# First edge stage of a two-layer graph network: feature scaling read from PSUM, and a new split order of the vector pairs between VectorE and GpSimd

**Profile.** The page is one execution under the profiler, slowest core; times in us unless marked ns, Lnnn a source line. Parts: engine busy times, 40 slices in busy tenths (PEclk is TensorE's granted clock), DMA queues, the critical chain, the costliest instruction groups (busy, mean ns, idle before and its releaser), DMA issues. The chain is left out here.

```text
span 5342.7 us, 76760 instructions
## 1 busy us (share of the span) xinstructions
PE 4620.6 (86%) x23237; PEld 2121.8 (40%) x23237; DVE 4011.4 (75%) x6065; ACT 1522.3 (28%) x3266; POOL 3683.3 (69%) x2051
## 2 busy tenths in 40 slices
PE   4886799999999999999999999999957777776999
PEld 3664222222222222222222222222246766674665
DVE  4886888888888888888888888888834444445887
ACT  4553011111111111111111111111056666654775
POOL 1223777777777777777777777777557777774666
PEclk9777899999999999999999999999967777787999
DMA  6886767677777767776767677777523333336886
GB/s 193 290 291 201 178 171 178 170 177 171 175 172 173 173 173 174 173 173 173 173 173 173 173 173 173 173 173 173 133 57 63 60 61 62 60 47 224 309 309 227
DMA packets 621652, 901.00 MB, mean 169 GB/s; under 512 B 211382, under 2 KB 564897, under 8 KB 621566
## 3 DMA queue, kind: packets, MB, share of 16 engines
q1 hardware_dynamic: 403663, 813.16, 53.9%
q0 software_dynamic: 214400, 85.00, 11.1%
q10 hardware_dynamic: 3503, 1.79, 0.2%
HBM read 656.85 MB, written 241.31 MB: 168 GB/s over the span
## 5 line engine op out<-in xcount | busy, mean ns | idle before, releaser
L818 POOL TENSOR_TENSOR e_duoP<-e_x_v,e_a_v 128x1000 f32<-128x1000 f32 x400 | 1067.4, 3027 | 22.6 <-PE e_ps_u L1018 21.6
L1018 PE MATMUL e_ps_u<-e_duoD,t_w_pair 128*64 128x500 f32 x3200 | 824.1, 616 | 187.8 <-DVE e_duoD L882 184.0
L874 DVE TENSOR_TENSOR e_duoD<-e_x_s,e_a_s 128x1000 f32<-128x1000 f32 x600 | 704.7, 1216 | 163.9 <-PE e_ps_u L1018 155.6
L908 DVE TENSOR_TENSOR e_prod<-e_ps_y,e_a_v 128x1500 f32<-128x1500 f32 x400 | 683.6, 1709 | 92.3 <-PE e_ps_r L1075 88.9
L810 POOL TENSOR_TENSOR e_duoP<-e_x_s,e_a_s 128x1000 f32<-128x1000 f32 x200 | 469.9, 2350 | 406.5 <-PE e_ps_u L1018 348.3
L908 DVE TENSOR_TENSOR e_prod<-e_ps_y,e_x_v 128x1500 f32<-128x1500 f32 x400 | 681.9, 1705 | 0.0
L1018 PE MATMUL e_ps_u<-e_duoP,t_w_pair 128*64 128x500 f32 x2400 | 626.8, 615 | 16.6 <-POOL e_duoP L810 16.3
L833 POOL DMA_INDIRECT x<-e_total,e_put x200 | 459.5, 2298 | 250.3 <-DMA x<-e_total,e_put 123.6
L1064 PE MATMUL e_ps_y<-e_sT,t_w_vec 64*128 64x500 f32 x1600 | 461.4, 666 | 10.6 <-DVE e_prod L908 10.5
L1075 PE MATMUL e_ps_r<-e_prod,t_sum_x 128*32 128x500 f32 x2400 | 448.9, 638 | 8.3 <-DVE e_prod L908 7.4
L882 DVE TENSOR_TENSOR e_duoD<-e_x_v,e_a_v 128x1000 f32<-128x1000 f32 x200 | 442.0, 2210 | 0.0
(11 more groups left out here) (201 smaller groups left out, 8094.6 us busy)
## 6 DMA issues: line engine op xcount, KB each, us to landing
e_a_v<-a_v SPq DMA_DIRECT2D x600, 250.0 KB
e_a_s<-a_s SPq DMA_DIRECT2D x400, 250.0 KB
e_x_v<-x_v SPq DMA_DIRECT2D x300, 250.0 KB
e_x_s<-x_s SPq DMA_DIRECT2D x200, 250.0 KB
n_pre<-agg SPq DMA_DIRECT2D x49, 768.0 KB, 6.7
n_odd<-agg_odd SPq DMA_DIRECT2D x49, 768.0 KB, 7.6
agg<-e_zero SPq DMA_DIRECT2D x200, 187.5 KB
agg_odd<-e_zero SPq DMA_DIRECT2D x200, 187.5 KB
```

What stands on the lines that cost most here:

```text
L818: nc.gpsimd.tensor_tensor(out[:, :, :], bcast(x_v[:, i, k, :], 1, 2), a_v[:, i, 2 * m:2 * m + 2, :], ALU.mult).then_inc(made_p, 1)
L874: nc.vector.tensor_tensor(out[:, :, :], bcast(x_s[:, k, :], 1, 2), a_s[:, 2 * m:2 * m + 2, :], ALU.mult).then_inc(made_d, 1)
L908: nc.vector.tensor_tensor(prod[y % 3][:, :, :], bcast(w, 1, 3), by, ALU.mult).then_inc(y_used, 1)
L1018: ins = nc.tensor.matmul(ps_u[half, 0:GE], T["w_pair"][:, first + n, :], x[:, n, :], start=(q == 0), stop=(q == len(BOTH) - 1))
```

**Old kernel.**

| what | before |
|---|---|
| median of 3 runs | 5341.33 us (5340.74 to 5355.43) |
| profiled execution: time, span | 5344.5 us, 5342.7 us |
| TensorE matmul busy | 4620.6 us (86%) |
| VectorE busy | 4011.4 us (75%) |
| GpSimd busy | 3683.3 us (69%) |
| ScalarE busy | 1522.3 us (28%) |
| mean granted TensorE clock | 0.906 |

**Reference program.**

```python
h = jnp.maximum(_layernorm(x, axis=-1), 0.0)
s = xj[:, :64]                          # xj = h[col]
v = xj[:, 64:].reshape(e, 32, 3)
m0 = s @ Wm_ss * dist * INV8 + jnp.einsum('eui,ei->eu', v, r_vec) @ Wm_vv * (INV_SQRT3 * INV_SQRT32)
m1 = (s @ Wm_sv)[:, :, None] * r_vec[:, None, :] * INV8 + jnp.einsum('eui,uw->ewi', v, Wm_vs) * dist[:, :, None] * INV_SQRT32
m0 = m0 + s @ Lm_s * INV8
m1 = m1 + jnp.einsum('eui,uw->ewi', v, Lm_v) * INV_SQRT32
...
u0 = jnp.einsum('nu,nv,uvw->nw', xs, a0, Wu_ss) * INV64 + jnp.einsum('nui,nvi,uvw->nw', xv, a1, Wu_vv) * (INV_SQRT3 * INV32)
u1 = jnp.einsum('nu,nvi,uvw->nwi', xs, a1, Wu_sv) * INV_SQRT2048 + jnp.einsum('nui,nv,uvw->nwi', xv, a0, Wu_vs) * INV_SQRT2048
```

**Patch.** VectorE's scaling reads the turned features in the PSUM banks themselves, where it read ScalarE's copies in SBUF; the scaled scalars no longer wait for the last of the four turns, only for the third, whose bank ScalarE has by then copied its first 64 rows from. ScalarE copies only those 64 rows of the third turn. In the order of the vector pairs the first two of each three are GpSimd's and the third VectorE's, where VectorE had the second of each three; the counts stay at 8 and 4. The first weighing of a group now waits for the group's spread features, which VectorE's first vector pair did ahead of it before.

```diff
-    SS, VV = "PPPPDDDDDDDDDDDD", "PDPPDPPDPPDP"
+    SS, VV = "PPPPDDDDDDDDDDDD", "PPDPPDPPDPPD"
...
                 def scale(c, b):
 
+                    turned_s, turned_v = (ps_ring[ring_bank(c, b, "turn", k)] for k in (2, 3))
+                    dve.wait_ge(attr_loaded, 64 * (c + 1))
+                    dve.wait_ge(ring_freed, ring_at(c, "turn", 2) + 1)
+                    nc.vector.tensor_tensor(hT_s[S0:2 * S0, :], turned_s[S0:2 * S0, 0:GE], dist[S0:2 * S0, :], ALU.mult)
                     dve.wait_ge(ring_freed, ring_at(c, "turn", 3) + 1)
-                    dve.wait_ge(attr_loaded, 64 * (c + 1))
-                    far_s = hT_s[S0:2 * S0, :]
-                    nc.vector.tensor_tensor(far_s, far_s, dist[S0:2 * S0, :], ALU.mult)
-                    nc.vector.tensor_tensor(far_v[:, :], hT_v[:, :], dist[0:VD, :], ALU.mult)
-                    nc.vector.tensor_tensor(dir_v[:, :], hT_v[:, :], dirs[:, :], ALU.mult).then_inc(scaled, 1)
+                    nc.vector.tensor_tensor(far_v[:, :], turned_v[0:VD, 0:GE], dist[0:VD, :], ALU.mult)
+                    nc.vector.tensor_tensor(dir_v[:, :], turned_v[0:VD, 0:GE], dirs[:, :], ALU.mult).then_inc(scaled, 1)
...
                 def weigh(c, b, y):
 
+                    if y == 0:
+                        dve.wait_ge(vector_spread, 288 * (c + 1))
                     dve.wait_ge(y_made, 16 * c + y + 1)
...
-                    out = (sT[b][0:S0, :], xT_v[:, :], hT_s[:, :], hT_v[:, :])[k]
-                    nc.scalar.copy(out, x[0:(S0, VD, 2 * S0, VD)[k], 0:GE]).then_inc(ring_freed, 1)
+                    out = (sT[b][0:S0, :], xT_v[:, :], hT_s[0:S0, :], hT_v[:, :])[k]
+                    nc.scalar.copy(out, x[0:(VD if k % 2 else S0), 0:GE]).then_inc(ring_freed, 1)
```

**Effect.** New time over old: 1.012, so slower.

The changed kernel takes 5408.86 us (median of 4 runs, 5398.24 to 5413.88) where the kernel before takes 5341.03 us (4 runs, 5337.07 to 5355.43): ratio 1.012, 95% interval 1.0101 to 1.0139. It is slower by 68 us, and the forecast was 5176 us. The profiled execution spans 5412.1 us, 69.4 us more than before.

The account below looks back on a forecast made before the run. The prediction took all engines to hang on VectorE in the middle of each group. The scaling's 4.9 us minus about 1.6 given back made 3.3 us a group, 165 us over 50: 5176 us, between 5095 and 5275.

Parts of the forecast that it names:

- The stall leaves VectorE's path: 246 us.: VectorE's first scaling, read from a bank, takes about 0.68 us; its whole 4.9 us a group, 246 us over 50, is won.
- VectorE's pairs stall beside GpSimd as they do now.: VectorE's four vector pairs still read two SBUF operands and are held beside GpSimd as before; no added time was named.
- About 1.6 us given back, GpSimd's second pair some 2 us later, and the message with it.: Spreading loads start some 3.3 us later, delaying GpSimd's second pair and the message some 2 us; about 1.6 us a group lost.
- The way to the other side that was named: Late spread and GpSimd's doubled first pairs hold TensorE and VectorE 5.5 us a group: 5371 us; slower had chance 0.08.

**Why the prediction was wrong.**

**Main cause.** The kernel was forecast at 5176 us and took 5409 us. Most of the difference is one term: 246 us, the whole time that VectorE stood in its first scaling, was counted as won. Scaling from the banks in fact won 56 us with the vector pairs in their old order (5288.4 us), because the stall passed to VectorE's next pair. In the new order it won nothing: with the new order alone, scaling still from SBUF, the kernel took 5406.9 us, with both 5408.9 us. The new order was charged about 80 us and cost 66 us with the scaling from SBUF and 120 us with the scaling from the banks. So 56 us were won and 120 us lost.

**Why the new order costs.** In both orders the message (the products that TensorE makes for the next group and that VectorE then turns) stands on TensorE behind the sums of two pairs of GpSimd's and one of VectorE's. The new order makes both engines' pairs late against VectorE's other work. First, VectorE's last vector pair of a group moves behind two more weighings (its products with TensorE's banks), the spreading loads that wait for it (they lay the next group's features out) start 3.3 us later against the group's end, and GpSimd's pairs wait 185.6 us for them over the 50 groups. Second, VectorE's first vector pair, which it made ahead of the weighings, is now made behind two of them, and its sum is the last ahead of the message. Each covers the other, as four kernels with the new order and the scaling from the banks show:

| | message behind VectorE's first pair | message ahead of it |
|---|---|---|
| spread late | 5408.9 us (the change) | 5406.9 us |
| spread 2.6 us earlier than before the change | 5430.0 us | 5277.2 us |

TensorE's waits for vector pairs, in the changed kernel and with the early spread alone (us in total, times, longest), show what covers what:

```profile
PE e_ps_u L1021 <- POOL e_duoP L818: 146.1, 97, 3.3
PE e_ps_u L1021 <- DVE e_duoD L882: 141.2, 80, 8.1
...
PE e_ps_u L1024 <- DVE e_duoD L885: 282.9, 99, 7.0
```

With the early spread the wait for GpSimd's pairs is gone (0.9 us), and the wait for VectorE's has doubled, because its first pair now falls into a run of GpSimd's. With either one mended nothing is gained. With both mended VectorE's wait for the message falls from 154.1 to 5.7 us (30 us of it come back in the wait ahead of adding the message, 28.7 to 59.1 us), and the time lies 132 us below the change and 1.24% (1.06 to 1.41) below the kernel before. So the order is not bad by itself: with the old order and the scaling from the banks the kernel took 5288.4 us.

**"The stall leaves VectorE's path: 246 us."** This is the step that failed. That VectorE stands still with two SBUF inputs beside GpSimd was read rightly, and the first scaling did fall from 4917 to 681 ns. But the stall belongs to no one operation: it can take whichever operation of VectorE with two SBUF inputs comes while GpSimd makes its pairs. With the scaling from the banks and the old order, VectorE's first pair came next and took the stall (4.60 us, ending 1.1 us behind GpSimd's run); the four pairs rose from 442.0 to 716.2 us, and the kernel gained 56 us, not 246. The Trainium skill states in "SBUF — State Buffer", section "SBUF: two separate sides", that VectorE with two SBUF inputs and a GpSimd instruction that reads SBUF exclude each other for a whole instruction, and in section "Who interferes with whom" that with at most one such input VectorE does not contend with GpSimd. The trace agrees on both: 0.67 us for a scaling from a bank beside GpSimd's pairs, 1.18 us for a pair alone, and up to 11.25 us for a pair beside them, which is longer than any one of GpSimd's (about 3 us each).

**"VectorE's pairs stall beside GpSimd as they do now."** This step failed with it: the pairs were charged nothing more. Their places move, and with them what they meet: the four pairs took 442.0 us before, 604.5 us after the change, 720.1 us with the new order and an early spread. A profile shows the stall for the places that it has; it is no constant of the instruction.

**"About 1.6 us given back, GpSimd's second pair some 2 us later, and the message with it."** GpSimd's second pair ended 2.0 us later against the comparison that opens the group (27.3 us behind it, before 25.3), so this was right; why 2 us were charged as 1.6 the forecast does not say. The size of the order's cost came out too small with the scaling from the banks: 5408.9 − 5288.4 = 120 us, 2.4 us a group. Of VectorE's parts that is 131.4 us more wait ahead of turning the message, 80.1 us ahead of the weighings and 24.3 us ahead of adding the message, less 111.7 us in the pairs. The message was charged for GpSimd's pair alone; that VectorE's first pair, which it also stands behind, is made later in the new order was not seen.

**The scaling's gain was counted beside an order that had already taken the stall away.** With the new order alone, the scaling from SBUF took 687 ns, because the late spread keeps GpSimd's pairs from running then; so the banks had nothing left to win there.

**The way to the other side that was named** (the late spread and GpSimd's two first pairs holding TensorE and VectorE, 5371 us) came true in part, but got a chance of 0.08: TensorE does wait 146.1 us for GpSimd's vector pairs, where it waited 0.3 us before. Alone it is not shown to be the cause, for with an early spread the time was 5430.0 us.

Three things are open. The early spread lies 2.6 us ahead of the spread before the change. With the spread of before, GpSimd's second run would start about 27.0 us behind the comparison (an estimate: its first run 20.0 us behind it, as before, and 7.0 us between the runs, as with the early spread). VectorE's first pair, 26.1 us behind it, would then start 0.9 us ahead of that run, and might not be held; so the late spread could still explain more of the order's cost than the four kernels show. The old order was not run with the message ahead, so whether the new order itself wins anything is not known. And how the cost splits between the pairs' stalls and the waits once both things are mended is not known, for no kernel without the stall was tried.

**What to carry to other kernels.**

When an operation stalls beside another engine, ask which operation will stand in its place once it is quick, and count only what leaves the order of the engine, not the stall. When pieces of work change places, follow for each engine what now stands ahead of the work that others wait for; here it was the message on TensorE, and exchanging two steps there, together with a weaker wait on the loads, turned a loss of 1.2% into a gain of 1.2%. Mending one of two delays that end at about the same moment can show nothing, so a miss with one mended does not clear it: try both together. And an operation that misses another engine's run by a fraction of a microsecond in one kernel can fall into it in the next, so look where an edit puts each start, not only whether a wait is gone.

**What the runs showed of the hardware that was not expected.**

How long a pair of VectorE's is held is not set by one GpSimd instruction. With the early spread, VectorE's first pair, 1.18 us alone, took 5.96 us: from 0.4 us behind the start of a run of two GpSimd pairs to 1.1 us behind its end. It was not let in between the two; in the records they overlap, each takes about 3.05 us, and the second starts 2.27 us behind the first. In the same group VectorE's second pair, which also started 0.4 us behind a run of two, took 2.95 us and ended 2.2 us ahead of the run's end. Where it was let in, GpSimd had waited 1.69 us for TensorE ahead of the run; where it was not, GpSimd had just issued an indirect transfer. Whether that is what sets the two apart was not tested. The longest hold, in the changed kernel, is 11.25 us over four GpSimd pairs in a row, and VectorE's record starts 0.39 us ahead of the first of them; another pair of that kernel, which starts 0.29 us ahead of a run (2096.08), was not held and took 1.19 us:

```profile
3587.38 11.25 DVE L882 TENSOR_TENSOR e_duoD<-e_x_v,e_a_v 128x1000 f32<-128x1000 f32 x1
...
3587.77 5.31 POOL L818 TENSOR_TENSOR e_duoP<-e_x_v,e_a_v 128x1000 f32<-128x1000 f32 x2
...
3592.28 5.27 POOL L810 TENSOR_TENSOR e_duoP<-e_x_s,e_a_s 128x1000 f32<-128x1000 f32 x2
```

The idle time that a held pair leaves on TensorE is paid twice. With the early spread, TensorE waited 4.64 us for VectorE's first pair, and over the 5.5 us behind that (2021.5 to 2027.0) its granted clock was 0.50, the 1.2 GHz level of its two; the message's first two products took 1.88 and 1.87 us. With the message ahead of the pair TensorE waited 1.82 us there, the granted clock stayed at 1.00 from 2004.5 to 2022.0, and the products took 1.05 and 1.00 us. The kernel before pays it too: behind a wait of 3.65 us for VectorE's first pair the granted clock was 0.50 from 2046 to 2051 us.
